# The low part of the shared layer's operand ahead of a batch's sum and statistics, in the last stage of a transformer layer

**Trace summary.** How to read it: one execution, slowest core, us unless ns; L and a number is a source line. 1 busy time by engine, 2 the same in 40 slices (tenths; PEclk the granted TensorE clock), 3 DMA queues, 4 the chain that set the end, 5 groups by cost and what they waited for, 6 DMA issues and landing times. The chain is left out here.

```text
span 906.6 us, 14973 instructions
## 1 busy us (share of the span) xinstructions
PE 776.3 (86%) x4690; PEld 481.3 (53%) x4690; DVE 651.8 (72%) x1256; ACT 521.3 (58%) x1047; POOL 372.9 (41%) x442
## 2 busy tenths in 40 slices
PE   4688998998999989989987868999998878888784
PEld 3543343443433434434332327778877878887673
DVE  4588689788798897977777746777764555553785
ACT  1226577776777777757766664344342566665363
POOL 4440171541813616307110011656574166766442
PEclk9959799999999999979989999999999899999998
DMA  8866537727758387356474302353467455555995
GB/s 156 248 124 174 132 72 175 185 85 159 146 133 181 81 193 164 98 140 138 119 164 76 160 4 74 120 181 123 146 200 187 124 177 167 169 170 179 301 163 93
DMA packets 112421, 133.29 MB, mean 147 GB/s; under 512 B 16724, under 2 KB 80726, under 8 KB 112344
## 3 DMA queue, kind: packets, MB, share of 16 engines
q1 hardware_dynamic: 98616, 108.39, 48.0%
q0 software_dynamic: 13248, 23.15, 9.9%
q10 hardware_dynamic: 480, 0.79, 0.4%
HBM read 68.18 MB, written 59.87 MB: 141 GB/s over the span
## 5 line engine op out<-in xcount | busy, mean ns | idle before, releaser
L480 DVE TENSOR_REDUCE negmax<-ring 128x2 f32<-128x1024 f32 x256 | 306.9, 1213 | 79.3 <-PE ring L643 78.3
L430 ACT ACTIVATE probs<-scores 128x512 f32<-128x512 f32 x498 | 273.6, 599 | 108.2 <-PE scores L661 105.2
L661 PE MATMUL scores<-q_st,k_st 64*128 64x512 f32 x498 | 206.6, 473 | 28.4 <-DMA q_st<-max_rows 14.7
L643 PE MATMUL ring<-k_st,q_st 48*128 48x512 f32 x512 | 185.9, 481 | 19.7 <-issue 6.1
L661 PEld LDWEIGHTS scores<-q_st,k_st 64*128 64x128 f32 x498 | 83.4, 192 | 176.7 <-ACT probs L430 106.1
L675 PE MATMUL av<-probs,v_aug 128*32 128x512 f32 x1024 | 142.5, 629 | 6.3 <-ACT probs L430 6.3
L331 POOL CAST part_r<-negmax 128x16 fp32r<-128x16 f32 x32 | 7.6, 239 | 206.7 <-DVE negmax L480 206.7
L643 PEld LDWEIGHTS ring<-k_st,q_st 48*128 48x128 f32 x512 | 72.5, 198 | 30.7 <-issue 18.1
L166 POOL TENSOR_TENSOR scratch<-qk_raw,cos 128x512 f32<-128x512 f32 x29 | 37.1, 1280 | 79.1 <-ACT qk_raw L383 78.0
L1534 POOL DMA_INDIRECT rows_out<-m_y,projected x48 | 47.4, 987 | 47.7 <-ACT m_y L1599 37.9
L1685 DVE TENSOR_TENSOR m_h_lo<-scores,m_h_hi 128x512 fp32r<-128x512 f32 x40 | 27.7, 692 | 51.9 <-ACT m_h_hi L1585 51.9
(11 more groups left out here) (253 smaller groups left out, 1643.0 us busy)
## 6 DMA issues: line engine op xcount, KB each, us to landing
q_st<-rows_in SPq DMA_DIRECT2D x96, 128.0 KB, 4.6
k_st<-rows_in SPq DMA_DIRECT2D x90, 128.0 KB, 5.4
experts<-split SPq DMA_DIRECT2D x8, 1024.0 KB, 5.9
projected<-records SPq DMA_DIRECT2D x48, 129.0 KB, 2.3
split<-O SPq DMA_DIRECT2D x24, 256.0 KB, 3.0
experts<-rows_out SPq DMA_DIRECT2D x10, 512.0 KB, 9.5
m_rows<-records SPq DMA_DIRECT2D x32, 129.0 KB, 2.4
X<-in_x SPq DMA_DIRECT2D x8, 512.0 KB, 5.1
```

The costliest lines, as they stand in the source:

```text
L430: nc.scalar.activation(probs[r // 2 % 2][r % 2][:, a, :], score_of(R)[:, a, :], ACT.Exp, scale=HD ** -0.5).then_inc(exp_done, 1)
L480: nc.vector.tensor_reduce(negmax[Gn % 2][:, t, 2 * p:2 * p + 2], ring[t % 2][:, :, :], AX.X, ALU.max, negate=True).then_inc(max_done, 1)
L643: last = nc.tensor.matmul(half[:, a, :], q[rows, t * P:(t + 1) * P], k[rows, :], start=True, stop=True)
L661: nc.tensor.matmul(score_of(R)[:, a, :], k[rows, kt * P:(kt + 1) * P], q[rows, :], start=True, stop=True).then_inc(sc_ps, 1)
```

**Starting point.**

| | before |
|---|---|
| device time, median of 3 | 911.28 us (909.47 to 913.54) |
| the profiled execution's own time | 908.39 us |
| its span | 906.6 us |
| PE, busy | 776.3 us (86%) |
| DVE, busy | 651.8 us (72%) |
| ACT, busy | 521.3 us (58%) |
| POOL, busy | 372.9 us (41%) |

**Reference program.**

```python
x = x + layernorm(attention(layernorm(x)))          # 16 heads of 16, rotary positions
x = x + layernorm(ffn(layernorm(x)))

def ffn(x):
    shared = (silu(x @ sfc1.T) * (x @ sfc2.T)) @ sfc3.T      # hidden size 512
    top_w, top_idx = top_k(x @ gate_w.T, 2)                  # 16 experts, hidden size 128
    moe = sum over the token's two experts of
          softmax(top_w) * (silu(x @ w1[e].T) @ w2[e].T)
    return moe + shared
```

**Change tried.** In VectorE's loop over the chunks of the last stage, `scale_of_mean`, `hidden_low` and `low` now stand ahead of `whole` and `statistics`. Earlier the order was `whole`, `scale_of_mean`, then (in the last chunk of a batch alone) `hidden_low` and `low`, then `statistics`, and in all other chunks `hidden_low` last. No instruction is added or taken away, and no other engine's order is changed.

```diff
             for m in range(M0, M1):
                 i, n = m // SC, m % SC
                 multiply(m)
+                if m - 1 in NORM_AT:
+                    scale_of_mean(NORM_AT[m - 1])
+                hidden_low(m)
+                if n == SC - 1 and i + 1 < B:
+                    low(i + 1)
                 if m in NORM_AT:
                     whole(NORM_AT[m])
-                if m - 1 in NORM_AT:
-                    scale_of_mean(NORM_AT[m - 1])
-                if n == SC - 1 and i + 1 < B:
-                    hidden_low(m)
-                    low(i + 1)
-                if m in NORM_AT:
                     statistics(NORM_AT[m])
-                if n < SC - 1 or i + 1 == B:
-                    hidden_low(m)
             whole(B - 1)
             statistics(B - 1)
             residual(B - 2)
```

**Outcome.** About level: a run takes 0.43% more time than it did.

The changed kernel takes 914.41 us against 911.29 us of the kernel before (medians of 42 executions each). The ratio, taken without the slowest executions of each (so it is not that of the medians), is 1.0043, with a 95% interval of 1.0023 to 1.0062, which is 2.1 to 5.7 us on 911.3. It is slower, as forecast, by 3.9 us where 4.7 were forecast. That is 0.43%: the prediction gave most of its chance (0.55) to a loss of over 0.5%, and the interval reaches to both sides of that line.

A forecast was written before the change was run, and what follows sets the result against it. VectorE was taken to set the last stage's pace. Early gains and new waits, followed through the multiplies, moved the end by +4.5 us: 911.3 + 4.5 = 915.8; a little for TensorE's clock made 916.0, range 912.0 to 919.5.

The forecast's parts named there:

- a loss of over 0.5%: Whole kernel: slower than the kernel before by more than 0.5%, given a chance of 0.55.
- the doubled sum: Second chunk's sum in the last stage: earlier hidden in the wait for GpSimd, forecast to stand open behind the low part.
- about 1.0 us in each chunk: VectorE after the 0.69 us multiply: forecast idle time per chunk until GpSimd's power allows the scale of the mean.
- The forecast step: VectorE in the last stage, one multiply to the next: forecast to grow from 4.73 to about 5.8 us.
- its strongest way to the other side: Last stage: shorter GpSimd power and TensorE kept at its clock let 3.6 us given back outweigh new waits: 909.5 us.
- The clock at the batch boundary: TensorE at the boundary: some 4 us standing; up to 2 us on top if its clock falls, a little counted.
- a boundary forecast too short: Batch boundary through TensorE, chunk 27 to 28: multiplies forecast at 872.8 and then 880.
- The early gain: Chunks 23 and 24: TensorE's low-part wait of 1.56 us given back, then the next low part 2.0 us earlier.

**Why the prediction was right, and where its terms were off.**

- **The direction and the size were right.** It was forecast that the kernel gets 4.7 us slower (of that 4.5 followed through chunk by chunk); the whole time rose by a ratio of 1.0043 (1.0023 to 1.0062), 3.9 us. The likeliest single outcome named, a loss of over 0.5%, is neither met nor excluded by that. From the first scale of the mean in chunk 24, set by GpSimd's transfers, to the last residual sum, the stage took 47.8 and 48.1 us in two traces of the kernel before, and 52.5 and 51.9 in two of the changed one: 4.2 us more on average.

- **The main cause: the batch's sum was the work that VectorE did while others worked for it, and the change took it away from there.** With the sum (`whole`, 1.2 us) put back behind the multiply, and the low part (`hidden_low`) still ahead of the statistics, the step from chunk to chunk fell from 5.52 to 4.73 us, that of the kernel before, and from the first scale of the mean to the end it took 46.0 us instead of 52.5. So the two halves of the change pull apart: the sum's new place cost 6.4 us in that comparison, and the low part's place ahead of the statistics, alone, left the stage some 2 us shorter than the 47.8 and 48.1 of the kernel before (one trace; the whole time, 0.999 with 0.9945 to 1.0035, can't confirm it).

- **Where the 4.6 us between the first traces lie.** Up to chunk 25's multiply 2.6 us are lost, since the doubled sum now stands open; in the next step, where the old kernel ran at half clock, 1.5 are won; three ordinary steps lose 2.2 together; the batch boundary loses 1.8; the last chunk wins 0.5.

- **What the lost work hid was named only by half, and too large.** The prediction said that VectorE would stand about 1.0 us in each chunk, for GpSimd's power alone. It stood 0.54, and with the wait for the power taken out the step was still 5.40: VectorE then waited 0.42 us for ScalarE's copy of the high part. So taking that wait away was worth 0.12 us per chunk. The rest of the 0.79 us per step is that the low part can't follow a bare multiply at once, whoever is waited for, and some 0.2 us between sum and statistics, where the scale of the mean used to stand. The forecast step was 5.8.

- **The power itself was shorter than assumed.** The forecast was worked out with 1.39 us. GpSimd's power took 1.02 or 1.03 in the new order's steady chunks, where VectorE ran the multiply beside it and no longer the low part. This is the first half of what the prediction gave as its strongest way to the other side (909.5 us); it was real but worth only 0.4 us per chunk, too little to turn the sign. The second half, that earlier low parts keep TensorE at its clock, came true behind chunk 24 (granted clock 1.00 in the first trace and 0.66 in the second, against 0.50 in both of the kernel before) and was lost again at the batch boundary.

- **The clock at the batch boundary cost more than was counted.** The prediction said that TensorE would stand some 4 us there, with up to 2 us on top if its clock fell, and counted only a little of it (0.2 us). TensorE stood 3.84 us in both traces of the changed kernel, and the granted clock behind that was 0.50 of full, the lower level, in one and 0.61 on average in the other. With that wait filled by idle products the clock stayed at 1.00 and the step to the next chunk fell from 9.16 to 6.86 us. In the second trace of the changed kernel that step was 8.38, so the clock cost 1.5 to 2.3 us. "TensorE: Matmul & The Clock Gate" of the Trainium skill (section "What's actually happening") says that the clock has two levels, and that idle time brings it down and activity up again; the traces agree: 0.50 behind waits of 4.87 and 4.41 us in the two traces of the kernel before, and 1.00 where the 3.84 us wait was filled.

- **The errors offset each other.** The multiplies were forecast at 5.6, 11.5, 17.3, 24.5, 30.4, 36.3 and 40.8 us behind the first scale. They came at 5.6, 11.1, 16.6, 25.8, 31.2, 36.7 and 40.9 in the first trace of the changed kernel: ahead while the shorter steps counted, behind once the clock had fallen. That the last is right to 0.1 us is partly luck: steps forecast too long and a boundary forecast too short cancel.

- **The early gain was real and reached nothing.** The 1.56 us wait of chunk 23 went away, and chunk 24's low part followed the scale of the mean at once (0.3 us instead of 2.4). But the doubled sum and the statistics now stood behind it, and the next multiply came 5.56 us after the scale instead of 2.97. What this lost, the step behind it gave back where the old order followed from there (4.71 us instead of 7.04). With the new order in the first five chunks alone the end came 48.1 us behind the scale, against 47.8 and 48.1 before: no gain in the stage.

- **What stays open.** Whether the new order also brings the first scale itself a little earlier; it came 10.6 to 12.7 us after chunk 23's multiply with the new order and 12.3 to 12.8 with the old. Most of that spread is a wait of GpSimd for a transfer that began before the change, of 11.4 to 14.6 us with the new order and 11.6 to 14.4 with the old. Behind it the old order took 0.3 and 1.0 us longer in two traces of three, in which a sum started while the first power was under way. Counted from that multiply the loss of the stage would be 2.6 us (63.0 and 63.1 us to the end, against 60.6 and 60.4), also within the interval of the whole time. Nor did the whole times of the experiments tell more than the stage: with the sum put back it was 0.999 (0.9945 to 1.0035), and with the new order in the early chunks alone 1.0038 (1.0007 to 1.0069), above what its stage shows. Something outside the stage may thus move a whole time by as much as the change did, and the agreement of 3.9 us with the stage's 4.2 does not rule that out for the main comparison.

**What to carry to other kernels.**

Before an instruction is pulled ahead on the engine that sets the pace, look at what stood in the gaps of the chain that it joins. A low part needs multiply, ScalarE's copy and then VectorE again, and some long independent work must stand between the two or the engine idles: with next to nothing there, the low part began 1.37 to 1.38 us after the start of the 0.69 us multiply. Here that work was the 1.2 us sum: putting the low part ahead of the statistics but behind the sum kept the step at 4.73 us. And a gain ahead of a wait that another engine ends is worth nothing if the work that filled this wait is moved behind it.

**What the runs showed of the hardware.**

GpSimd's power of 128x4 elements has two lengths once it stands clear of transfers that GpSimd issues, and they go with what VectorE starts just ahead of it. The GpSimd timeline of the kernel with the new order in the first five chunks alone has both in one run:

```profile
874.44 1.03 POOL L1525 TENSOR_TENSOR m_rstd<-m_vareps,halves 128x4 f32<-128x4 f32 x1 [4.46 <-DVE m_vareps L1664]
878.54 1.39 POOL L1525 TENSOR_TENSOR m_rstd<-m_vareps,halves 128x4 f32<-128x4 f32 x1 [0.48 <-DVE m_vareps L1664]
```

VectorE's timeline of the same run at these moments:

```profile
874.27 0.69 DVE L1627 TENSOR_TENSOR m_silu<-m_silu,ring 128x512 f32<-128x512 f32 x1
...
878.36 0.69 DVE L1631 TENSOR_TENSOR m_h_lo<-m_silu,m_h_hi 128x512 fp32r<-128x512 f32 x1
```

Beside the multiply, which takes one operand from PSUM (`ring`), the power takes 1.03 us; beside the low part, which reads two operands from SBUF, 1.39. It is the same in all eight traces: 1.02 or 1.03 beside the multiply or an idle VectorE, 1.39 or 1.40 when a low part or a residual sum had started up to 0.2 us ahead. The first power of each trace is left out; it stands among transfers and took 1.9 to 2.9 us. "SBUF — State Buffer" of the Trainium skill (section "Who interferes with whom") says that a VectorE instruction with two SBUF inputs contends with a GpSimd instruction that reads SBUF. The traces agree for one that starts ahead of the power, at about 0.37 us each time. But a batch's sum, which also reads two operands from SBUF, started 0.50 us into the power in the kernel with the sum put first (867.70, where the power began at 867.20), and neither became longer: 1.02 us the power, 1.22 the sum. So it is not enough that the two run side by side. No run here takes the low part's second operand from PSUM, so the cause itself was not tried.
